# Group 0 by token halves and single weight blocks, with the first weight blocks on ScalarE's DMA queue

**Profile.** How to read it: one execution, slowest core, us unless ns; L and a number is a source line. 1 busy time by engine, 2 the same in 40 slices (tenths; PEclk the granted TensorE clock), 3 DMA queues, 4 the chain that set the end, 5 groups by cost and what they waited for, 6 DMA issues and landing times.

```text
span 322.7 us, 3913 instructions; the slowest of 8 cores (321.8 to 322.7 us)
## 1 busy us (share of the span) xinstructions
PE 313.3 (97%) x1385; PEld 259.0 (80%) x1385; DVE 208.2 (65%) x312; ACT 160.6 (50%) x260; POOL 198.8 (62%) x182
## 2 busy tenths in 40 slices
PE   3899999999999999999999999999999999999996
PEld 2688888888888888888888888888888888888885
DVE  4496888999625876768524695789521586765112
ACT  2599889724614359524704438833802437842000
POOL 3587999999963189543880358645790328746410
PEclk9999999999999999999999999999999999999999
DMA  7999103240024032040025004040013200000002
GB/s 171 322 290 345 45 1 133 65 130 2 29 101 130 2 130 66 0 132 1 8 90 163 2 22 175 0 131 2 1 65 107 90 0 0 3 0 0 0 35 98
DMA packets 11443, 24.92 MB, mean 77 GB/s; under 512 B 1184, under 2 KB 1440, under 8 KB 10912
## 3 DMA queue, kind: packets, MB, share of 16 engines
q1 hardware_dynamic: 11424, 24.67, 23.8%
HBM read 20.46 MB, written 4.21 MB: 76 GB/s over the span
## 4 chain that ended last, share of the span: by engine, by line
PE 95%; DMA 3%; SPq 1%; ACT 1%; DVE 0%; issue 0%
PE psum L943 30%; PE psum L945 30%; PE psum L944 30%; PE psum L965 3%; DMA w_raw<-weights 3%; SPq L210 1%; ACT w_hi L422 0%; PE psum L1010 0%; PE psum L1009 0%; PE psum L1008 0%; ACT pair_hi L425 0%; DVE res L912 0%; SPq L217 0%; SPq L220 0%
## 5 line engine op out<-in xcount | busy, mean ns | idle before, releaser
L943 PE MATMUL psum<-pair_hi,w_hi 128*128 128x512 f32 x304 | 118.3, 389 | 0.0
L944 PE MATMUL psum<-pair_lo,w_hi 128*128 128x512 f32 x304 | 118.3, 389 | 0.0
L945 PE MATMUL psum<-pair_hi,w_lo 128*128 128x512 f32 x304 | 118.3, 389 | 0.0
L945 PEld LDWEIGHTS psum<-pair_hi,w_lo 128*128 128x128 f32 x304 | 57.0, 188 | 11.9
L944 PEld LDWEIGHTS psum<-pair_lo,w_hi 128*128 128x128 f32 x304 | 57.1, 188 | 11.9
L943 PEld LDWEIGHTS psum<-pair_hi,w_hi 128*128 128x128 f32 x304 | 57.1, 188 | 11.7
L496 ACT ACTIVATE ex<-psum,vecs 128x512 f32<-128x512 f32 x32 | 24.8, 776 | 52.6 <-PE psum L945 52.6
L261 POOL TENSOR_TENSOR pair_lo<-pair_raw,pair_hi 128x512 fp32r<-128x512 f32 x32 | 41.4, 1309 | 10.6 <-ACT pair_hi L425 10.6
L756 DVE TENSOR_TENSOR_SCAN y_raw<-ones,carry,psum 128x512 f32<-128x512 f32 x32 | 39.2, 1268 | 0.6
L309 POOL TENSOR_TENSOR y_raw<-y_raw,qq 128x512 f32<-128x512 f32 x16 | 21.3, 1331 | 20.6 <-DVE qq L763 19.7
L306 POOL COPY carry<-y_raw 128x2 f32<-128x2 f32 x16 | 3.4, 213 | 46.9 <-DVE y_raw L756 46.9
(11 more groups left out here) (78 smaller groups left out, 485.6 us busy)
## 6 DMA issues: line engine op xcount, KB each, us to landing
res<-x_tok SPq DMA_DIRECT2D x16, 256.0 KB, 4.0
res<-x_t SPq DMA_DIRECT2D x4, 1024.0 KB, 5.8
out_t<-res SPq DMA_DIRECT2D x15, 256.0 KB, 2.0
w_raw<-weights SPq DMA_DIRECT2D x3, 1024.0 KB, 15.8
w_raw<-weights SPq DMA_DIRECT2D x2, 1536.0 KB, 20.4
xn<-x_t SPq DMA_DIRECT2D x6, 512.0 KB, 5.3
rows<-stat_rows SPq DMA_DIRECT2D x3, 512.0 KB, 4.0
w_raw<-weights SPq DMA_DIRECT2D x2, 512.0 KB, 9.3
```

What stands on the lines that cost most here:

```text
L943: pe.matmul(to, w_hi[:, n, c], hi[:, c], start=(c == 0), stop=False)
L944: pe.matmul(to, w_hi[:, n, c], lo[:, c], start=False, stop=False)
L945: return pe.matmul(to, w_lo[:, n, c], hi[:, c], start=False, stop=(c == CB - 1))
```

**Timings so far.**

| what | value |
|---|---|
| time, median of 3 | 325.02 us (324.86 to 325.19) |
| profiled execution: time, and span of its slowest core | 324.48 us, 322.7 us |
| PE busy over the span | 313.3 us, 97% |
| 0 to 14.95 us: PE, ACT, GpSimd, DVE busy; DMA share | 8.22, 4.76, 5.97, 6.10 us; 0.86 |
| 14.95 to 25.97 us: PE, ACT, GpSimd, DVE busy | 11.02, 10.26, 9.68, 9.84 us |
| 25.97 to 36.00 us: PE, ACT busy | 10.03, 9.90 us |
| 36 to 60 us: PE, GpSimd busy | 24.00, 23.71 us |
| four transposes of one token tile, undisturbed | 0.60 us |
| granted TensorE clock in every stretch | 1.00 |
| 0 to 40 us, all DMA | 237 GB/s mean |

**Task.**

```python
xn = layernorm(x)
# attention branch: linear attention with running sums over time
q, k, v = split(xn @ Wqkv.T + bqkv)
q, k = elu(q * scale) + 1, elu(k * scale) + 1
den = clip(sum_d(q * cumsum(k)), 1e-3)
y = (q * cumsum(k * v) / den) @ Wproj.T + bproj
# feed-forward branch: token shift, x_prev is xn one token earlier
xr, xk = mu_r * xn + (1 - mu_r) * x_prev, mu_k * xn + (1 - mu_k) * x_prev
f = sigmoid(xr @ W_r.T) * (square(relu(xk @ W_k.T)) @ W_v.T)
out = x + y + f
```

**Change tried.** The first four weight blocks are four DMAs from ScalarE's queue. VectorE, ScalarE and TensorE go through the group in two halves of 256 tokens. Of the four first jobs, the two products with the high weights are done for each half (256 columns), the product with the low weights once for 512 columns. The copy to `xn` goes from VectorE to ScalarE, one token tile at a time; the first shifted operand now waits for all four tiles. The core of the diff:

```diff
-RAMP = 5
-KEEP = 2
+RAMP = 7
-W_BATCHES = [(0, 2), (2, 4), (4, 8), (8, 12), (12, 16), (16, 22), (22, 28)]
+W_BATCHES = [(0, 1), (1, 2), (2, 3), (3, 4), (4, 8), (8, 12), (12, 16), (16, 22), (22, 28)]
...
@@ sync
-            load_tokens(0)
+            for t in range(TILES):
+                load_tile(0, t)
             sp.dma_start(vecs[:], vectors).then_inc(vec_loaded, 16)
-            load_weights(0)
-            load_weights(1)
-            for b in range(2, len(W_BATCHES)):
+            for b in range(4, len(W_BATCHES)):
                 load_weights(b)
...
@@ gpsimd
-            for t in range(TILES):
-                tile_inverse(t)
-            for n in range(6):
+            tile_inverse(0)
+            tile_inverse(1)
+            w_low(0)
+            tile_inverse(2)
+            tile_inverse(3)
+            for n in range(1, 6):
                 w_low(n)
...
@@ scalar
-                    act.wait_ge(xn_done, c + 1)
-                    act.wait_ge(xs_lo_done, c + 1)
+                    act.wait_ge(xn_done, TILES)
+                    act.wait_ge(xs_lo_done, TILES)
...
+            def tile_high(t):
+                act.wait_ge(tile_T, t + 1)
+                round_hi(tile_of(s_pair(0)[0], t), x_T(t)).then_inc(xs_hi_done, 1)
+
+            def tile_copy(t):
+                act.wait_ge(xs_lo_done, t + 1)
+                act.activation(tile_of(xn[:, :, PAD:PAD + G], t), x_T(t), ACT.Copy).then_inc(xn_done, 1)
...
+            for b in range(FIRST):
+                first, end = W_BATCHES[b]
+                act.dma_start(w_raw[:, first:end], weights[first:end].rearrange("n p c o -> p n c o")).then_inc(w_loaded[b], 16)
+
             act.wait_ge(tok_loaded[0], 16)
             round_hi(ka_hi[:, 0], res[:, 0]).then_inc(ramp_ready, 1)
-            for n in range(FIRST):
-                w_high(n)
-            for c in range(CB):
-                xs_high(0, c)
+            w_high(0)
+            tile_high(0)
+            tile_high(1)
+            w_high(1)
+            w_high(2)
+            w_high(3)
+            tile_copy(0)
+            tile_copy(1)
+            tile_high(2)
+            tile_high(3)
+            tile_copy(2)
+            tile_copy(3)
             w_high(4)
             xk_before(0, 0)
+            xk_before(0, 1)
             w_high(5)
-            xk_before(0, 1)
-            w_high(6)
             xk_before(0, 2)
-            xk_high(0, 0)
             xk_before(0, 3)
-            for c in range(1, CB):
+            for c in range(CB):
                 w_high(6 + c)
                 xk_high(0, c)
...
@@ vector
-            for t in range(TILES):
+            def tile_moments(t):
                 tile_stats(0, t)
                 aggregate(0, t).then_inc(tile_mean, 1)
                 tile_epsilon(t)
-                if t > 1:
-                    tile_normalise(t - 2)
-            tile_normalise(TILES - 2)
-            tile_normalise(TILES - 1)
+
+            tile_moments(0)
+            tile_moments(1)
+            tile_normalise(0)
+            tile_normalise(1)
+            tile_low(0)
+            tile_low(1)
+            tile_moments(2)
+            tile_moments(3)
+            tile_normalise(2)
+            tile_normalise(3)
+            tile_low(2)
             dve.wait_ge(vec_loaded, 16)
...
-            for c in range(CB):
-                x_low(c)
-                x_copy(c)
+            tile_low(3)
...
             q_whole(0, 3)
+            w_low(20)
             divide(0, 2)
-            w_low(20)
...
@@ tensor
-                ramp(KEEP)
...
-            for c in range(CB):
-                pe.wait_ge(xs_hi_done, c + 1)
-                for n in range(FIRST):
-                    if c == 0:
-                        pe.wait_ge(w_hi_ready, n + 1)
-                    first_pass(w_hi, hi, n, c, start=(c == 0))
...
+            transpose_tile(0)
+            ramp(1)
+            transpose_tile(1)
+            ramp(1)
+            pe.wait_ge(xs_hi_done, 2)
+            high_by_high(0, first_half)
+            high_by_high(1, first_half)
+            pe.wait_ge(xs_lo_done, 2)
+            high_by_low(0, first_half)
+            high_by_low(1, first_half)
+            high_by_high(2, first_half)
+            high_by_low(2, first_half)
+            transpose_tile(2)
+            transpose_tile(3)
+            high_by_high(3, first_half)
+            high_by_low(3, first_half)
+            pe.wait_ge(xs_hi_done, 4)
+            for n in range(FIRST):
+                high_by_high(n, second_half)
+            pe.wait_ge(xs_lo_done, 4)
+            for n in range(FIRST):
+                high_by_low(n, second_half)
+                low_by_high(n)
```

More of the change, by code:

```diff
@@ L175, in earlier, with x_T, tile_of @@
             return xn[:, c, PAD - 1:PAD - 1 + G]
-        def x_T(c):
-            return psum[:, FIRST + c]
+        def x_T(t):
+            return psum[:, FIRST + t].rearrange("p (c k) -> p c k", k=P)
+        def tile_of(x, t):
+            return x[:, :, t * P:(t + 1) * P]
         def shift_bank(g, kind, c):
-            return x_T(c) if g == 0 and kind == VEC_MU_K else spare
+            return psum[:, FIRST + c] if g == 0 and kind == VEC_MU_K else spare
         def k_pair(g):
@@ L203, in _, with load_tile @@
         def _(sp):
+            def load_tile(g, t):
+                sp.dma_start(res[:, t], tok_rows[g][:, t]).then_inc(tok_loaded[t], 16)
             def load_tokens(g):
@@ L209, in load_tokens @@
                 for t in range(TILES):
-                    sp.dma_start(res[:, t], tok_rows[g][:, t]).then_inc(tok_loaded[t], 16)
+                    load_tile(g, t)
             def load_xt(g, half):
@@ L471, in xs_high @@
                 hi, lo = s_pair(g)
[L472 to L475, removed]
                 if c == 0:
@@ L675, in tile_normalise, with tile_low @@
                                   ALU.subtract, ALU.mult).then_inc(tile_norm, 1)
[L677 to L681, removed]
+            def tile_low(t):
                 hi, lo = s_pair(0)
-                dve.wait_ge(xs_hi_done, c + 1)
-                dve.tensor_tensor(lo[:, c], x_T(c), hi[:, c].bitcast(F32), ALU.subtract).then_inc(xs_lo_done, 1)
+                dve.wait_ge(xs_hi_done, t + 1)
+                dve.tensor_tensor(tile_of(lo, t), x_T(t), tile_of(hi, t).bitcast(F32), ALU.subtract).then_inc(xs_lo_done, 1)
             def row_stats(g, t):
@@ L954, in _, with transpose_tile @@
             ramp(RAMP)
-            for t in range(TILES):
+            def transpose_tile(t):
                 pe.wait_ge(tile_norm, t + 1)
                 for c in range(CB):
-                    last = pe.transpose(x_T(c)[:, t * P:(t + 1) * P], res[:, t, c * P:(c + 1) * P], ident[:])
+                    last = pe.transpose(x_T(t)[:, c], res[:, t, c * P:(c + 1) * P], ident[:])
                 last.then_inc(tile_T, 1)
-                ramp(KEEP)
             hi, lo, _ = operands(0, JOBS[0][0])
-            def first_pass(weights, operand, n, c, start=False, stop=False):
-                return pe.matmul(bank(0, *JOBS[n]), weights[:, n, c], operand[:, c], start=start, stop=stop)
@@ L982, in _, with first_pass, high_by_high @@
-            for n in range(FIRST // 2, FIRST):
+            def first_pass(weights, operand, n, c, tokens, start=False, stop=False):
+                return pe.matmul(bank(0, *JOBS[n])[:, tokens], weights[:, n, c], operand[:, c, tokens], start=start, stop=stop)
+            first_half, second_half = slice(0, HALF), slice(HALF, G)
+            def high_by_high(n, tokens):
+                pe.wait_ge(w_hi_ready, n + 1)
+                for c in range(CB):
+                    first_pass(w_hi, hi, n, c, tokens, start=(c == 0 and tokens == first_half))
@@ L983, in _, with high_by_low, low_by_high @@
+            def high_by_low(n, tokens):
+                for c in range(CB):
+                    first_pass(w_hi, lo, n, c, tokens)
+            def low_by_high(n):
                 weights_ready(n)
                 for c in range(CB):
-                    done = first_pass(w_lo, hi, n, c, stop=(c == CB - 1))
+                    done = first_pass(w_lo, hi, n, c, slice(0, G), stop=(c == CB - 1))
                 done.then_inc(mm[JOBS[n][0]], 1)
+            transpose_tile(0)
+            ramp(1)
```

**Effect.** Change in run time: +0.92%.

The changed kernel takes 328.0 us against 325.0 us (328.2 us is its median over all executions): a ratio of 1.0092, 95% interval 1.0078 to 1.0106. It is slower by about 3.0 us, where 2.3 us less was forecast. Some executions have a die at a lower clock and take longer; the numbers of this text come from the others, except where it says all.

What follows compares the result with a forecast made beforehand. TensorE was taken to bound the kernel, through when real matmuls begin and whether they stay fed. An earlier first pass gained 2.5 us, held at 2.3 by job 17's reserve: 325.0 - 2.3 = 322.7 us, range 321.7 to 324.5.

Steps and rivals of the forecast that it cites:

- What bounds the start: Group 0: TensorE never idles from 14.95 us; real matmuls begin late because the weights' transfer is on the chain until 13.24 us.
- Tile 1 (the second) at about 6 us: Start of group 0: token tile 1, sharing the DMA engines with the weights, arrives at about 6 us.
- The prediction's own strongest case against itself: Shared DMA engines push tile 1 to 8.5 us, exponentials push GpSimd 3.5 us, job 17 waits: 325.8 us; slower 0.06.
- Normalisation of tile 1 in 0.55 us: VectorE before the first pass: normalisation takes 0.55 us, after moments of about 1.0 and inverse with handovers of about 1.1.
- the first pass begun at 10.0 us: TensorE in group 0: the first pass begins near 10.0 us, 4.9 us earlier, needing only two token tiles and block 0.
- First pass over at 23.5 us, 1 to 2 us of idle time: TensorE: 11.3 us of matmuls plus some 1 to 2 us idle; one-by-one jobs begin near 23.5 instead of 25.97 us.
- The pace of 0.12 us for 256 columns: First pass on TensorE: 64 matmuls of 256 columns at 0.12 us each, by the distance of two starts.
- ScalarE's first exponential (of the first k job) 0.5 us later: ScalarE takes over four copies, so its first exponential, at 25.30 us before, and GpSimd's chain come about 0.5 us later.
- The low weights of job 17 done 2.9 us before they are needed: Block 17's low weights end at 58.39 us, job at 61.3: reserve 2.9, less 0.5 leaves 2.4; gain held at 2.3 us.
- more for later jobs: Waits after job 17's have more reserve than its 2.9 us.
- The gain that was forecast: Whole kernel: about 2.3 us gained, from 325.0 to 322.7 us; chance of faster 0.85.

Runs made afterwards that it cites:

- both edits: Changed kernel with the first four weight blocks behind the tokens on sync's queue and GpSimd's low weights after VectorE's tile work: 327.5 us, ratio 1.0042.

**Why the prediction was wrong.**

Main cause: putting the first four weight blocks on a second queue makes the token tiles late, and the earlier weights let GpSimd hold VectorE up. On the slowest core the second token tile came 3.9 us later, and each of two normalisations beside a GpSimd operation took 1.48 us instead of 0.55. With the weights put back behind the tokens 1.0042 remained of the ratio of 1.0092, with GpSimd held back 1.0023; the intervals of these two overlap, so which weighs more is open. In the old order of work the second queue alone made 1.0088 (328.5 us), and 1.0072 with GpSimd held back; part of this is TensorE's transposes and filling matmuls at half pace, which the late tiles put on the chain.

The late start of the one-by-one jobs is 1.70 us of the 3.2 us by which the slowest core's span grew. Another 1.36 us is TensorE waiting for low weights ahead of jobs 17 and 22: GpSimd had those of job 17 ready 5.5 us later than before. These waits stood in every kernel with the new order of work, also with the weights put back and GpSimd held back, and in none with the old order. That they come from ScalarE's later start on the exponentials is argued from the order of work and not shown, as no run put its four copies back on VectorE.

Point by point:

- **What bounds the start.** The weights' transfer was named as what the first pass waited for. That was right for the core read (core 1), but on cores 3, 4 and 6 of the kernel before the chain of waits led through a token tile and through TensorE's transposes and filling matmuls at half pace, to a pass that began at most 0.7 us before core 1's. The new order, with fewer fillers and two tiles ahead of the pass, did start it earlier, by 1.4 us on core 1. That the start is what counts was wrong here: the pass started earlier and ended later, as it took 14.1 us instead of 11.0.
- **Tile 1 (the second) at about 6 us.** This term of the sum was mis-sized: its statistics began at 6.71 to 8.65 us. The slowest core sets the time, and on core 1 tile 1 was 3.9 us later than before, with 2.65 us over the forecast. The prediction's own strongest case against itself had tile 1 at 8.5 us through the weights' share of the DMA engines, and that is what the slowest core showed; slower was given a chance of 0.06. The Trainium skill ("DMA: Bandwidth & Descriptors", section "Queues, rings and completion order") has the two issuing engines' queues on the same 16 DMA engines, which take turns between queues with work. The trace agrees: both queues ran together, at 231 GB/s over the first 15 us against 236 before, so no bandwidth was gained.
- **Normalisation of tile 1 in 0.55 us, and with it the first pass begun at 10.0 us.** This is the step that failed in kind. The 0.55 us was read from a stretch in which GpSimd had no weights to work on. Beside a low-weights operation it took 1.48 us, for tile 1 and again for tile 3, and two small operations on the vectors took 0.65 and 1.33 instead of 0.17 and 0.23 us. The trace of before had shown it: on core 6 those two took 1.25 and 1.33 us beside GpSimd's low weights. With GpSimd held back all four fell to 0.55, 0.55, 0.16 and 0.23 us, and the time by 0.7 points (1.0092 to 1.0023). The Trainium skill ("SBUF — State Buffer", section "SBUF: two separate sides") says the port pair that VectorE and GpSimd share is an exclusive lock, held for a whole instruction, and that the loser waits. The trace agrees: VectorE's operation, issued 0.07 us after GpSimd's, ended 0.3 us after it.
- **First pass over at 23.5 us, 1 to 2 us of idle time.** It ended at 25.7 to 27.7 us. On core 1 it was 4.2 us late: 2.65 us from tile 1's arrival, 0.93 from its normalisation, and 0.6 within the pass, which took 14.1 us for 13.5. With GpSimd held back the pass took about 13.2 us. Even on the core with the earliest tile 1 (6.71 us) the pass began at 11.63 and ended at 25.73 us, since the statistics of tile 2, put after the low parts of tiles 0 and 1, began at 12.22 instead of 10.8 us, and tile 3 was locked again. The pace of 0.12 us for 256 columns was right. TensorE waited for the transposes of tiles 2 and 3 about 1.5 us, within what was put.
- **ScalarE's first exponential (of the first k job) 0.5 us later.** It came 5.1 us later on core 1, at 30.38 us. The four copies were counted, not what they wait for: the last needs the low part of tile 3, which VectorE gave only at 21.65 us, behind the locked operations. With GpSimd held back the exponential came at 25.4 to 28.3 us.
- **The low weights of job 17 done 2.9 us before they are needed, and more for later jobs.** The reserve was real, but 0.5 us was taken off it for GpSimd's delay and GpSimd's chain shifted by 5.5 us: its low weights ended at 63.90 us, 0.1 us before the job. Job 22 had less reserve than claimed: its low weights were done 2.5 us ahead before (72.43 against 25.97 + 18 x 2.72 = 74.93 us), they come from VectorE and not from GpSimd, and 0.3 to 0.6 us was waited there.

The gain that was forecast did not show even with both causes gone: with the weights behind the tokens, GpSimd held back and TensorE kept busy, the kernel took 325.3 and 326.5 us against 325.7 us. The first weight block then comes only at 9 to 11 us, so the pass begins at 10.7 to 12.6 us, and the waits at jobs 17 and 22 stay. Moving only tile 1 and block 0 ahead of everything else was not tried.

**What to carry to other kernels.**

When a transfer is started beside one that is already waited for, price the one that was there: here both together moved no more bytes a second than one (231 against 236 GB/s), and the core whose tile came last set the time. A duration read from a stretch was good here only beside the same neighbours (0.55 us alone, 1.48 us beside GpSimd); before moving GpSimd's work earlier, look at which VectorE operations will now run beside it. And in a chain that goes through four engines, follow each one's last input, not its busy time: the later jobs paid for a copy that waited for VectorE.

**What the runs showed of the hardware that was not expected.**

- An f32 normalisation of 128x512 (one tensor operand, in SBUF) takes 0.55 us alone and 1.48 us when a GpSimd subtraction of 1.26 us had begun just before, on all eight cores. VectorE's subtraction with PSUM and SBUF operands did not show it: for tile 2 it took 0.68 us in the middle of GpSimd's three low-weights operations (18.56 us, core 1).
- TensorE's granted clock fell to 0.50 around 12 to 16 us where it had idled for block 0, and was back at 1.00 by 18 to 20 us. With both edits in, it did so on four of eight cores, which had idled 1.70 to 2.38 us and ended the first pass at 25.6 to 26.5 us, the others at 23.9 to 25.1. With four more filling matmuls ahead of that gap it stayed at 1.00 on every core. The length of the gap does not decide it alone: with only the weights put back it fell on core 1 after 2.90 us, and stayed at 1.00 on core 7 after 2.94 us. On core 1 the four transposes of tile 0 ahead of the gap had taken 1.05 us, on core 7 0.60 us. The Trainium skill ("TensorE: Matmul & The Clock Gate", section "Part 1: The HAM clock gate") has these two levels, 1.2 and 2.4 GHz. The trace agrees: 256-column matmuls, 0.12 us apart elsewhere, were 0.21 us apart there (eight from 14.02 to 15.73 us, core 7 with both edits).
- In the old order with the late tiles, pairs of 512-column filling matmuls took 0.85 us from 15.10 us on, 0.43 each instead of 0.23, in a stretch whose recorded granted clock is 1.00. The kernel before had the same early on (core 1, until about 11.4 us). That record does not show every slow stretch; why is open.
- The arrival of a tile differs between the cores far more with two queues (tile 1's statistics at 6.71 to 8.65 us) than with one (4.53 to 4.95 us before, 4.46 to 5.62 us with the weights put back).
